# A graph layer's kernel whose edge sort is changed from running sums and picks on VectorE to counts by TensorE, with six chunks instead of five

## The chip, the cores and the metric

The kernel runs on one core of one Trainium2 chip. The metric is the device time of one execution in microseconds (us), the median of three runs. Its engines are TensorE (PE in the rows; PEld is its weight load), VectorE (DVE), ScalarE (ACT), GpSimd (POOL) and SyncE (SP), each with an instruction queue of its own; they wait for one another by semaphores. DMAs are issued from the queues of SP, ACT and POOL.

## The reference

6250 nodes with 128 features, 100,000 edges; everything is float32.

```python
edge_h = concatenate([x[src], edge_embed], axis=1)
edge_m = einsum('ef,of->eo', edge_h, a)
powers = -leaky_relu(edge_m @ a_2[0], negative_slope=0.2)
edge_e = exp(powers)
e_rowsum = segment_sum(edge_e, src)          # 0 becomes 1e-12
h_prime = segment_sum(edge_e[:, None] * edge_m, src)
return h_prime / e_rowsum[:, None]
# around it: h = relu(layernorm(x)); x + layer(h, (src, dst), edge_attr)
```

The order of the edges in src is random, so each edge has to find the sum of its source node.

## The kernel before

The 100,000 edges are 782 tiles of 128 rows. Eight tiles are a group (98 groups), seven groups a round (14 rounds), and `CHUNKS` cuts the rounds into chunks that are sorted one by one. A node belongs to one of 49 windows of 128 nodes (plus one bucket for padding: `BUCKETS` is 50).

Each chunk goes through these stages, in the order that the table `PLAN` writes out by hand for every engine:

1. Sort. For each bucket VectorE makes a mask of the edges in it (`count_bucket`, 50 instructions), sums all masks along the row with one scan (`scan_chunk`), multiplies counts and masks (`mask_counts`), and then, in `rank_chunk`, picks with 25 instructions the count that belongs to each edge and adds the start of its bucket, while ScalarE (`shift_chunk`) does it for the other 25 and TensorE (`half_sums`) adds up all fifty. The result is each edge's row in the sorted order. It also makes the list that says which window each sorted tile belongs to (`table_chunk`).
2. Feed, group by group. SP loads edge rows and a broadcast of the edges' places (`load`, `load_places`; `pass_on` counts the semaphore `landed`). VectorE's `start_group` makes the one-hot of places and of windows (`window_hot`) and dots the edge rows with a vector; TensorE's `look_up` fetches node scores; `end_group` picks and adds them. ScalarE's `scale_rows` takes the exponential and scales the eight tiles. One group is fed ahead of the next: `feed_group(g)` is `end_group(g)` and `start_group(g + 1)`.
3. Scatter. POOL issues an indirect DMA for each tile, which writes its 128 rows to their sorted places in DRAM (`ordered`). Before that, SP has filled this part of DRAM with zeros (`fill`, 3.7 MB for a round; a chunk of n rounds needs n + 1 of them, and POOL waits for the chunk's fills).
4. Pairs. Once all groups of a chunk are scattered, its sorted rows are read back, eight tiles at a step, and TensorE sums them by one-hots (`step`); in the same loops the next chunks' groups are fed.

At the end come the last products and the output. The feed buffer has 14 groups, so SP reloads a slot only after POOL has scattered it.

Ahead of the first feed, node statistics (`node_stats`), ScalarE's relu of the nodes (`node_relu`) and the node scores (`nodes`) have to be done, since every edge looks up a score.

Of the kernel before, what the change touches and what calls it, by code (L numbers as in the profile page):

```python
# [7 lines left out]
ALU = mybir.AluOpType  # L28
# [29 lines left out]
CHUNKS = [2, 4, 4, 3, 1]  # L58
# [6 lines left out]
MAXT = max(CHUNKS) * RT  # L65

# [4 lines left out]
BB = 5  # L71
DVE_HALF, DVE_BUFS, ACT_BUFS = 25, 3, 2
# [19 lines left out]
    ("count", 0), ("stats",), ("scan", 0), ("rank", 0), ("nodes",), ("feed", 0, 2), ("table", 0), ("feed", 2, 3),  # L92
    ("feed", 5, 4, "count", 1), ("self",), ("scan", 1), ("feed", 9, 3, "mask", 1), ("rank", 1), ("feed", 12, 2), ("table", 1), ("feed", 14, 7),
    ("pairs", 0, 0, 3, 21, 4), ("feed", 33, 4, "count", 2), ("scan", 2), ("feed", 37, 3, "mask", 2), ("rank", 2), ("table", 2),
    ("feed", 40, 11),
    ("pairs", 1, 0, 2, 51, 4), ("feed", 59, 4, "count", 3), ("scan", 3), ("feed", 63, 2, "mask", 3), ("rank", 3), ("table", 3),
    ("pairs", 1, 2, 4, 65, 4), ("feed", 73, 2, "count", 4), ("scan", 4), ("feed", 75, 2, "mask", 4), ("rank", 4), ("table", 4),
    ("pairs", 1, 4, 5, 77, 2),
    ("pairs", 2, 0, 4, 79, 4), ("pairs", 2, 4, 5, 95, 3),
    ("pairs", 3, 0, 4, 98, 0), ("pairs", 4, 0, 2, 98, 0),  # L100
]


def blocks_scores(entry):

    return entry[0] in ("scan", "rank") or (entry[0] == "table" and entry[1] > 0)


def fed_by(entry):

    what, *at = entry
    if what == "feed":
        return at[0], at[1]
    if what == "pairs" and at[4]:
        return at[3], (at[2] - at[1]) * at[4]
    return None


def mask_parts(c):

    for what, *at in PLAN:
        if what == "feed" and at[2:] == ["mask", c]:
            return GT * at[1]
    return 1


MASK_PARTS = [mask_parts(c) for c in range(len(CHUNKS))]


def late_lookups():  # L130

    late, sorted_since, last = set(), False, None
    for entry in PLAN:
        if blocks_scores(entry):
            sorted_since = True
        groups = fed_by(entry)
        if groups:
            if sorted_since and last is not None:
                late.add(groups[0])
            sorted_since, last = False, groups  # L140
    return late


LATE = late_lookups()


def stretches(c, r0, r1, g0):

    cuts = {r0, r1} | {r for r in (r1 - 1, CHUNKS[c]) if r0 < r < r1}
    if (c == 0 and r0 == 0) or g0 in LATE:  # L150
        cuts.add(r0 + 1)
    cuts = sorted(cuts)
    return list(zip(cuts, cuts[1:]))


def run_feeds(engine, g0, n, feed_group):
    lo, hi = g0 + (g0 in LATE), g0 + n - 1
    if lo > g0 and n > 1:
        feed_group(g0)
    if hi - lo > 1:  # L160
        with engine.Fori(lo, hi) as g:
            feed_group(g)
    elif hi > lo:
        feed_group(lo)
    feed_group(hi)


def run_pairs(engine, c, r0, r1, g0, per, step, feed_group):

    after = {(j + 1) * RG // per - 1: j for j in range(per)}  # L170
    for lo, hi in stretches(c, r0, r1, g0):
        def body(r):
            for k in range(RG):
                step(c, r, k)
                if k in after:
                    feed_group(g0 - per * r0 + per * r + after[k])
# [17 lines left out]
def gnn_kernel(nc, x, src, edge_attr, a, a_2, out):  # L194
    ctx = ExitStack()
    with ctx:
# [18 lines left out]
        window_hot = sb("window_hot", [P, GT, BUCKETS], BF16)  # L215
        score_parts = sb("score_parts", [P, 3, BUCKETS], BF16)
        score_rest = sb("score_rest", [P, BUCKETS], F32)
        src_row = sb("src_row", [P, TILES], I32)
# [143 lines left out]
        def picks_before(c):  # L362

            return c * DVE_HALF
# [958 lines left out]
```

## Time and profile before

| what | value |
|---|---|
| median of 3 runs | 1145.99 us (1145.43 to 1147.1) |
| the profiled execution: its own time | 1146.8 us |
| its span in the profile | 1145.0 us |
| busy: PE, DVE, ACT, POOL | 603.7, 837.1, 617.7, 768.5 us |
| mean DMA rate | 255 GB/s |

The span is the time from the first to the last instruction that the profiler saw; the execution's own time has 1.8 us more around it. Busy times overlap, and none of them is the whole span: what is slow must be read from what waits for what.

### The profile page before, as it was taken

The page shows a single profiled execution, that of the slowest core. Times are in us where ns is not written, and L with a number is a line of the kernel's source. Part 1 is how long each engine was busy: PE and PEld are TensorE (multiplying, and loading weights), DVE is VectorE, ACT ScalarE, POOL GpSimd, SP SyncE. Part 2 cuts the span into 40 slices and gives each one's busy share as a digit, 9 for nine tenths or more (in the row PEclk, how much of TensorE's full clock was granted, in tenths as well). Part 3 has the DMA queues.
Part 4 walks back from the last instruction along what each step waited for, and adds up shares of the span by engine and source line. Part 5 has one row for each costly group of instructions (what it writes and reads, how often), then busy time and mean ns, then how long its engine had stood idle before and what let it go on. Part 6 is the DMA issues. An engine that isn't in the chain of part 4 may idle for free. (4 is left out here: it accounts for less than half of the span.)

```text
span 1145.0 us, 21979 instructions
## 1 busy us (share of the span) xinstructions
PE 603.7 (53%) x5549; PEld 535.5 (47%) x5550; DVE 837.1 (73%) x3215; ACT 617.7 (54%) x1994; POOL 768.5 (67%) x819
## 2 busy tenths in 40 slices
PE   1422618228663016322754006861878773879997
PEld 0411618227553015321644006751767663777886
DVE  7788894889785696773656596968368954957697
ACT  3625534548664114353645215773459971978775
POOL 2027777677777777777777777777777777777402
PEclk9955759557776557655777557885588975989999
DMA  9999998699873747469787474795649989689634
GB/s 287 370 286 375 373 376 282 168 339 364 301 254 122 256 127 240 114 187 382 235 294 242 144 240 132 260 379 187 223 142 382 304 268 296 176 302 288 246 130 113
DMA packets 203973, 291.59 MB, mean 255 GB/s; under 512 B 19367, under 2 KB 144518, under 8 KB 203750
## 3 DMA queue, kind: packets, MB, share of 16 engines
q1 hardware_dynamic: 160852, 167.63, 46.1%
q10 hardware_dynamic: 18002, 69.95, 17.6%
q0 software_dynamic: 25024, 52.90, 13.1%
q8 instruction: 39, 0.64, 0.2%
q14 instruction: 56, 0.46, 0.1%
HBM read 158.94 MB, written 131.47 MB: 254 GB/s over the span
## 5 line engine op out<-in xcount | busy, mean ns | idle before, releaser
L580 POOL DMA_INDIRECT ordered_rows<-feed,dest x782 | 753.4, 963 | 313.4 <-issue 241.8
L893 PE MATMUL psum<-back,hots 128*128 128x129 f32 x2128 | 331.4, 314 | 37.1 <-DVE hots L1238 26.7
L893 PEld LDWEIGHTS psum<-back,hots 128*128 128x128 f32 x2128 | 296.8, 221 | 75.2 <-issue 73.5
L733 ACT ACTIVATE apart<-lanes,back 128x128 bf16<-128x128 bf16 x504 | 161.3, 389 | 155.5 <-PE psum L893 126.7
L674 ACT ACTIVATE feed<-feed 128x128 f32<-128x128 f32 (+1 forms) x784 | 238.7, 387 | 0.3 <-issue 0.2
L858 PE MATMUL psum<-score_parts,place_hot 128*128 128x50 bf16 x2352 | 99.9, 205 | 256.2 <-DVE place_hot L1127 225.6
L858 PEld LDWEIGHTS psum<-score_parts,place_hot 128*128 128x128 bf16 x2352 | 91.7, 110 | 265.9 <-DVE place_hot L1127 233.3
L1136 DVE SCALAR_TENSOR_TENSOR junk<-feed,psum 128x128 bf16<-128x128 f32 x784 | 181.3, 279 | 0.0
L666 ACT ACTIVATE feed<-leaky 128x8 f32<-128x8 f32 (+2 forms) x98 | 20.4, 208 | 258.6 <-DVE leaky L1161 258.6
L1127 DVE TENSOR_SCALAR place_hot<-place_rows,lane 128x1024 bf16<-128x1024 bf16 (+1 forms) x98 | 50.8, 518 | 141.6 <-SPq L431 140.1
L1238 DVE TENSOR_TENSOR hots<-psum,back 128x512 f32<-128x512 f32 (+1 forms) x133 | 94.4, 710 | 6.5 <-DMA back<-ordered_rows 6.4
L1209 DVE TENSOR_TENSOR acc<-acc,psum 128x387 f32 (+1 forms) x119 | 66.0, 555 | 36.2 <-PE psum L893 23.9
L696 ACT ACTIVATE picked<-sorting,shift 128x224 f32<-128x224 bf16 (+3 forms) x125 | 52.6, 425 | 67.1 <-PE psum L812 45.2
L737 ACT ACTIVATE hots<-apart 128x512 f32<-128x512 bf16 (+1 forms) x133 | 80.8, 607 | 4.2
L1030 DVE SCALAR_TENSOR_TENSOR picked<-sorting,shift 128x224 f32<-128x224 bf16 (+3 forms) x125 | 47.4, 385 | 47.3 <-PE psum L809 45.6
L987 DVE TENSOR_TENSOR_SCAN sorting<-sorting,psum 128x11200 bf16<-128x11200 bf16 (+2 forms) x4 | 70.6, 17653 | 0.1
L880 PE MATMUL psum<-zeros 1*128 1x387 bf16 x105 | 39.3, 374 | 50.0 <-DVE acc L1209 46.0
L1148 DVE TENSOR_TENSOR chosen<-psum,window_hot 128x400 f32<-128x400 f32 x98 | 55.3, 565 | 14.1 <-PE psum L858 12.7
L812 PE MATMUL psum<-picked,ident 128*128 128x224 f32 (+3 forms) x250 | 64.5, 344 | 0.0
L809 PE MATMUL psum<-picked,ident 128*128 128x224 f32 (+3 forms) x250 | 64.3, 343 | 0.0
L1136 DVE DVE_READ_ACCUMULATOR junk<-feed,psum 128x1 f32 x784 | 62.6, 80 | 0.0
L1156 DVE TENSOR_REDUCE zed<-chosen 128x8 f32<-128x408 f32 x98 | 56.6, 578 | 8.0 <-DVE chosen L1148 5.4
(158 smaller groups left out, 652.1 us busy)
## 6 DMA issues: line engine op xcount, KB each, us to landing
ordered_rows<-empty SPq DMA_DIRECT2D x19, 3696.0 KB, 19.3
back<-ordered_rows ACTq DMA_DIRECT2D x123, 528.0 KB, 6.0
feed<-in_edge_attr SPq DMA_DIRECT2D x97, 512.0 KB
place_rows<-places SPq DMA_DIRECT2D x98, 256.0 KB, 4.9
ordered_rows<-feed,dest POOLq DMA_INDIRECT x782
back<-ordered_rows SPq DMA_DIRECT2D x10, 528.0 KB
self_part<-acc ACTq DMA_DIRECT2D x1, 3234.0 KB, 16.5
acc<-in_x SPq DMA_DIRECT2D x4, 768.0 KB, 8.7
```

Of the source, the lines that this page charges most:

```text
L580: pool.indirect_dma_start(out=ordered, out_offset=bass.IndirectOffsetOnAxis(ap=dest[:, n:n + 1], axis=0), in_=feed[:, n * ROW:(n + 1) * RO ...
L674: last = act.activation(emb, emb, ACT.Copy, scale=tags[:, u, PROB:PROB + 1])
L733: act.activation(apart[:, v * P:(v + 1) * P], lanes[:, :], ACT.Abs, bias=tags[:, u, PLACE:PLACE + 1], scale=-1.0).then_inc(apart_done, 1)
L737: act.activation(hots[:, u0 + n:u0 + GT, :].rearrange("p u n -> p (u n)"), apart[:, 0:mine * P], ACT.Relu, bias=1.0, scale=-1.0).then_inc( ...
L809: pe.matmul(ranks(c, SUMS, tiles), ident[:, :], picked[:, k * tiles:(k + 1) * tiles], start=False, stop=False, skip_group_check=True).then ...
L812: pe.matmul(ranks(c, SUMS, tiles), ident[:, :], picked[:, a * tiles:(a + 1) * tiles], start=False, stop=b == DVE_HALF - 1, skip_group_chec ...
L858: last = pe.matmul(bank(SCORES, u * BUCKETS, BUCKETS), place_hot[:, u * P:(u + 1) * P], score_parts[:, part, :], start=part == 0, stop=par ...
L893: last = pe.matmul(psum[:, bass.ds(outs[u], FEAT + 1)], hots[:, hot_buffer(k) * GT + u, :], back[:, n:n + FEAT + 1], start=False, stop=u = ...
L987: done(dve.tensor_tensor_scan(count[:, 0:flat], hot[:, 0:flat], none, 0.0, ALU.add, ALU.max))
L1136: dve.scalar_tensor_tensor(out=junk[:, u, :], in0=feed[:, bass.ds((slot * GT + u) * ROW, FEAT)], scalar=1.0, in1=bank(CONSTS, EDGE_W, FEAT ...
L1209: dve.tensor_tensor(sums[:, 0], sums[:, 0], new[:, 0], ALU.add).then_inc(acc_done, 1)
L1238: dve.tensor_tensor(hots[:, u0:u0 + n, :], bank(CONSTS, LANES, P).rearrange("p (a n) -> p a n", a=1).to_broadcast(shape), tags[:, 0:n, PLA ...
```

## The change

The sort has no scans and no picks any more. `make_hots` compares a group's buckets with the numbers 0 to 49 in one instruction (the same one-hot that `window_hot` was, kept in a ring of 56 groups). `totals` sums them over the partitions on TensorE, one row for each group; `base_sums` and `base_chunk` turn these into the first row of every bucket in every group. When a group is fed, TensorE's `block_ranks` adds up three counts for each of its 8 x 50 places: the base, the tiles of the group before this one, and the partitions before this one. VectorE picks the right one of 50 by a product with the one-hot (`row_parts`) and a sum, and shifts its bits (`rank_rows`). So a group's rows are known as it is fed, and each feed goes through bank SCORES twice: `block_ranks`, `row_parts`, then `look_up`, `end_group`.

There are six chunks, the first with one round instead of two. The node rows' products (`self`) are spread over nine groups. The fills of the first chunk are issued from ScalarE's queue, two instead of three, and no longer stand in SP's.

```diff
-CHUNKS = [2, 4, 4, 3, 1]
+CHUNKS = [1, 3, 4, 3, 2, 1]
 PLAN = [
-    ("count", 0), ("stats",), ("scan", 0), ("rank", 0), ("nodes",), ("feed", 0, 2), ("table", 0), ("feed", 2, 3),
-    ("feed", 5, 4, "count", 1), ("self",), ("scan", 1), ("feed", 9, 3, "mask", 1), ("rank", 1), ("feed", 12, 2), ("table", 1), ("feed", 14, 7),
...
+    ("stats",), ("hots", 0), ("base", 0), ("nodes",), ("feed", 0, 2), ("table", 0), ("feed", 2, 4, "hots", 1), ("base", 1),
+    ("feed", 6, 1), ("table", 1), ("feed", 7, 9, "self"),
+    ("feed", 16, 4, "hots", 2), ("pairs", 0, 0, 2, 20, 3), ("base", 2), ("feed", 26, 2), ("table", 2), ("feed", 28, 4),
...
+    ("pairs", 2, 0, 3, 65, 4), ("base", 5), ("table", 5), ("pairs", 2, 3, 5, 77, 4), ("feed", 85, 1),
+    ("pairs", 3, 0, 4, 86, 3), ("pairs", 4, 0, 3, 98, 0), ("pairs", 5, 0, 2, 98, 0),
 ]
@@ block.sync
-            sp.wait_ge(pool_set, 4)
-            fill(0, 0)
             sp.wait_ge(place_stored, 16 * BLOCKS)
...
-            while fills < CHUNKS[0] + 1:
-                fill(fills, 0)
-                fills += 1
@@ block.scalar
+            for r in range(CHUNKS[0] + 1):
+                act.dma_start(ordered_g[r * RG:(r + 1) * RG, :, :].rearrange("g p r -> p g r"),
+                              empty[:, :, :].to_broadcast([P, RG, GT * ROW])).then_inc(filled[0], 16)
...
-                act.activation(dest[:, bass.ds((g % SLOTS) * GT, GT)], src_row[:, bass.ds(g * GT, GT)], ACT.Copy)
+                act.wait_ge(dest_done, g + 1)
@@ block.tensor
+            def block_ranks(g, c):
+                if isinstance(g, int) and g == FIRST_GROUP[c]:
+                    pe.wait_ge(bases_done, c + 1)
+                if not isinstance(g, int) or g > 0:
+                    pe.wait_ge(chosen_done, g)
+                group = pick[:, bass.ds(g - FIRST_GROUP[c], 1)].to_broadcast([ROWS, P])
+                for part in range(2):
+                    pe.matmul(bank(SCORES, 0, GT * BUCKETS), group,
+                              base_parts[:, c % 2, part:part + 1, :].to_broadcast([ROWS, GT, BUCKETS]),
+                              start=part == 0, stop=False)
+                for u in range(GT - 1):
+                    pe.matmul(bank(SCORES, (u + 1) * BUCKETS, (GT - 1 - u) * BUCKETS), ones_bf[:, :],
+                              hots_of(g, u, 1).to_broadcast([P, GT - 1 - u, BUCKETS]), start=False, stop=False)
+                pe.matmul(bank(SCORES, 0, GT * BUCKETS), below[:, :], hots_of(g, 0, GT).rearrange("p a n -> p (a n)"),
+                          start=False, stop=True).then_inc(rank_ready, 1)
...
             def look_up(g):
                 pe.wait_ge(place_hot_done, g + 1)
+                pe.wait_ge(rank_picked, g + 1)
@@ block.vector
+            def rank_rows(g, u):
+                if u == 0:
+                    dve.wait_ge(rank_picked, g + 1)
+                    dve.tensor_reduce(bits[:, 0, :].bitcast(F32), row_parts[:, :, :], axis=AX_X, op=ALU.add).then_inc(rank_summed, 1)
...
-            def start_group(g, aside=None):
+            def start_group(g, todo=(), c=None, part=None):
...
-                dve.tensor_tensor(window_hot[:, :, :],
...
+                dve.wait_ge(rank_ready, g + 1)
+                dve.tensor_tensor(row_parts[:, :, :], bank(SCORES, 0, GT * BUCKETS).rearrange("p (t w) -> p t w", w=BUCKETS),
+                                  hots_ring[:, bass.ds(g % RING, 1), :].rearrange("p a (t w) -> p (a t) w", w=BUCKETS),
+                                  ALU.mult).then_inc(rank_picked, 1)
+                for h in todo:
+                    make_hots(h, 1)
                 for u in range(GT):
...
-                    if aside:
-                        aside(u)
+                    rank_rows(g, u)
+                    if todo and u == GT // 2 - 1:
+                        add_totals(c, part)
```

VectorE, from the node statistics (`moments`, `rstd`) to the node scores, before:

```order
L1104 RECIPROCAL rstd<-rstd 128x49
L987 SCALAR_TENSOR_TENSOR sorting<-sorting 128x5600
L991 COPY ends<-sorting 128x50
L1001 TENSOR_TENSOR sorting<-sorting 128x2800
L1127 TENSOR_SCALAR place_hot<-place_rows,lane 128x1024
L1130 TENSOR_TENSOR window_hot<-psum,bucket 128x400
L1136 SCALAR_TENSOR_TENSOR junk,chosen<-feed,psum 128x128 x8
L1009 COPY rows_before<-psum 128x51
...
L1030 SCALAR_TENSOR_TENSOR picked<-sorting,shift 128x112 x25
...
L1111 SCALAR_TENSOR_TENSOR back,inv<-acc,node_w 128x128 x49
```

and the same place after:

```order
L1075 RECIPROCAL rstd<-rstd 128x49
L978 TENSOR_TENSOR ring<-psum,bucket 128x2800
L988 TENSOR_REDUCE group_rows<-psum 32x50
...
L1014 TENSOR_TENSOR base_parts<-base,base_parts 7x50
L1120 TENSOR_SCALAR place_hot<-place_rows,lane 128x1024
L1124 TENSOR_TENSOR row_parts<-psum,ring 128x400
...
L1113 TENSOR_TENSOR dest<-bits 128x8
L1130 SCALAR_TENSOR_TENSOR junk,chosen<-feed,psum 128x128 x2
L1082 SCALAR_TENSOR_TENSOR back,inv<-acc,node_w 128x128 x49
```

The scan, the masks, the picks and what follows them are gone; one wide compare, one sum and nine small instructions stand there, and the first group's `start_group` (`place_hot` to the last `junk`) is now the last thing ahead of the node scores. The 50 compares that stood ahead of the statistics are gone too.

VectorE, one group of those that also make the one-hots of the next chunk (groups 3 to 6), after:

```order
L1120 TENSOR_SCALAR place_hot<-place_rows,lane 128x1024
L1124 TENSOR_TENSOR row_parts<-psum,ring 128x400
L978 TENSOR_TENSOR ring<-psum,bucket 128x400 x5
L1130 SCALAR_TENSOR_TENSOR junk,chosen<-feed,psum 128x128
L1098 TENSOR_REDUCE bits<-row_parts 128x8
...
L988 TENSOR_REDUCE more_rows<-psum 32x50
L994 TENSOR_TENSOR group_rows<-group_rows,more_rows 32x50
...
L1113 TENSOR_TENSOR dest<-bits 128x8
```

Before, a group had there `place_hot`, `window_hot`, eight dots (`junk`) and, in some groups, `count_bucket` or `mask_counts` between the dots.

TensorE, one such group, after; before, only the last row stood there:

```order
L806 MATMUL psum<-base_parts,pick 128x400 x2
L811 MATMUL psum<-ring,ones_bf 128x350
L811 MATMUL psum<-ring,ones_bf 128x300
L811 MATMUL psum<-ring,ones_bf 128x250
L811 MATMUL psum<-ring,ones_bf 128x200
L811 MATMUL psum<-ring,ones_bf 128x150
L811 MATMUL psum<-ring,ones_bf 128x100
L811 MATMUL psum<-ring,ones_bf 128x50
L813 MATMUL psum<-ring,below 128x400
L783 MATMUL psum<-ring,slide 32x400 x5
L860 MATMUL psum<-score_parts,place_hot 128x50 x24
```

The ten matmuls of `block_ranks` come ahead of each `look_up`, and the five of `totals` between them in four groups of a chunk.

## Rows read from the trace of the kernel before

**Rows 1.** The page, busy times of the engines and the costliest group.

```profile
PE 603.7 (53%) x5549; PEld 535.5 (47%) x5550; DVE 837.1 (73%) x3215; ACT 617.7 (54%) x1994; POOL 768.5 (67%) x819
...
L580 POOL DMA_INDIRECT ordered_rows<-feed,dest x782 | 753.4, 963 | 313.4 <-issue 241.8 <-ACT feed L674 71.6
```

**Rows 2.** Waits: engine, line, who ended it; total us, times, longest us.

```profile
DVE place_hot L1127 <- SPq L431: 140.1, 31, 20.9
...
POOL ordered_rows L580 <- ACT feed L674: 71.6, 9, 69.2
```

**Rows 3.** Timeline of POOL: start us, us, what [idle before].

```profile
76.98 1.13 POOL L580 DMA_INDIRECT ordered_rows<-feed,dest  x1 [69.20 <-ACT feed L674]
...
205.14 1.14 POOL L580 DMA_INDIRECT ordered_rows<-feed,dest  x1 [6.59 <-issue]
...
1073.61 0.96 POOL L580 DMA_INDIRECT ordered_rows<-feed,dest  x1 [0.30 <-issue]
```

**Rows 4.** The chain of work that ended last: start us, us, what.

```profile
1073.61 3.10 DMA ordered_rows<-feed,dest
1076.85 3.73 DMA back<-ordered_rows
```

**Rows 5.** Timeline of VectorE up to the first scatter.

```profile
8.76 4.98 DVE L978 TENSOR_SCALAR sorting<-bucket 128x112 bf16<-128x112 bf16 x50
...
25.56 11.76 DVE L987 TENSOR_TENSOR_SCAN sorting<-sorting 128x5600 bf16<-128x5600 bf16 x1
...
39.13 0.48 DVE L1127 TENSOR_SCALAR place_hot<-place_rows,lane 128x1024 bf16<-128x1024 bf16 x1
...
41.67 0.20 DVE L1009 COPY rows_before<-psum 128x51 f32<-128x51 f32 x1
...
61.38 0.29 DVE L1111 SCALAR_TENSOR_TENSOR back<-acc,node_w 128x128 bf16<-128x128 f32 x1 [0.23 <-DVE src_row L1047]
...
74.57 0.57 DVE L1148 TENSOR_TENSOR chosen<-psum,window_hot 128x400 f32<-128x400 f32 x1 [1.28 <-PE psum L858]
```

**Rows 6.** Timeline of ScalarE, the relu of the nodes.

```profile
25.05 14.40 ACT L632 ACTIVATE acc<-acc,moments 128x128 f32<-128x128 f32 x49
```

**Rows 7.** Timeline of SP's queue, DMAs of the places.

```profile
19.48 2.94 SPq L394 DMA_DIRECT2D place_rows<-places  x3
...
31.16 0.34 SPq L394 DMA_DIRECT2D place_rows<-places  x1
```

**Rows 8.** DMA queues from 38 to 50 us, while two fills run alone.

```profile
q1 hardware_dynamic: 1196, 4.98, 102.6%
```

**Rows 9.** DMA queues from 532 to 538 us: packets, MB, share.

```profile
q10 hardware_dynamic: 471, 1.78, 73.4%
...
q1 hardware_dynamic: 465, 0.24, 13.2%
```

**Rows 10.** Timeline of VectorE and TensorE in one group's feed.

```profile
75.88 0.48 DVE L1127 TENSOR_SCALAR place_hot<-place_rows,lane 128x1024 bf16<-128x1024 bf16 x1
...
76.27 0.57 DVE L1130 TENSOR_TENSOR window_hot<-psum,bucket 128x400 bf16<-128x400 f32 x1
...
76.41 1.18 PE L858 MATMUL psum<-score_parts,place_hot 128*128 128x50 bf16 x24 [1.88 <-DVE place_hot L1127]
...
76.75 0.28 DVE L1136 SCALAR_TENSOR_TENSOR junk<-feed,psum 128x128 bf16<-128x128 f32 x1
...
78.42 0.57 DVE L1148 TENSOR_TENSOR chosen<-psum,window_hot 128x400 f32<-128x400 f32 x1
```

**Rows 11.** Timeline of VectorE, the first chunk's table from start to next group.

```profile
82.26 0.25 DVE L1055 TENSOR_SCALAR sorting<-pair_no,first_tile 50x168 bf16<-50x168 int16 x1
...
86.24 0.57 DVE L1148 TENSOR_TENSOR chosen<-psum,window_hot 128x400 f32<-128x400 f32 x1 [0.30 <-DVE table L1078]
```

**Rows 12.** Windows: stretch, us, PE, PEld, DVE, ACT, POOL busy, clock, DMA.

```profile
205.00:250.00 45.00, 10.37 (x194) 8.61 (x194) 37.78 (x179) 23.89 (x93) 34.24 (x35) 0.50 0.85 247
860.00:900.00 40.00, 34.35 (x322) 30.10 (x322) 36.02 (x149) 37.14 (x123) 30.55 (x32) 0.83 1.04 363
```

More of the change, by code:

```diff
@@ L97 @@
[L97 to L100, printed above, removed]
-]
[L104 to L116, printed above, removed]
@@ L119, in mask_parts @@
-def mask_parts(c):
-    for what, *at in PLAN:
[L122 to L141, printed above, removed]
@@ new lines, with chunk_of, reads_before @@
+    ("pairs", 2, 0, 3, 65, 4), ("base", 5), ("table", 5), ("pairs", 2, 3, 5, 77, 4), ("feed", 85, 1),
+    ("pairs", 3, 0, 4, 86, 3), ("pairs", 4, 0, 3, 98, 0), ("pairs", 5, 0, 2, 98, 0),
+]
+FIRST_GROUP = [RG * r for r in FIRST]
+def chunk_of(g):
+    return max(c for c in range(len(CHUNKS)) if FIRST_GROUP[c] <= g)
+def reads_before(g):
+    n = 1
+    for what, *at in PLAN:
+        if what == "feed" and at[2:3] == ["hots"]:
+            n += sum(at[0] + j < g for j in range(at[1]))
+    return n
@@ new lines, in parts_to, with run_feeds, share @@
+def parts_to(c):
+    return sum(next((at[1] for what, *at in PLAN if what == "feed" and at[2:] == ["hots", d]), 1) for d in range(c))
+def run_feeds(engine, g0, n, feed_group):
+    hi = g0 + n - 1
+    assert not any(g0 < g <= hi for g in FIRST_GROUP)
+    if n > 2:
+        with engine.Fori(g0, hi) as g:
+            feed_group(g, chunk_of(g0))
+    elif n == 2:
+        feed_group(g0, chunk_of(g0))
+    feed_group(hi, chunk_of(hi + 1))
+def share(total, part, parts):
+    return range(total * part // parts, total * (part + 1) // parts)
@@ L456, in _ @@
                 load(2 * RG + k, k, k)
-                if k % 2 == 0 and fills < FILL_AHEAD + 2:
+                if fills < FILL_AHEAD + 2:
                     fill(fills, fill_chunk[fills])
@@ L498, in _ @@
             sp.dma_start(self_early, own[:, 0:SELF_EARLY, 0:FEAT]).then_inc(final_loaded, 16)
-            for k in range(RG):
-                pass_on(ROUNDS - 1, k, False, last=True)
             def start_chunk(c):
@@ new lines, in totals @@
+            def totals(c, part, parts, g=None):
+                if g is not None:
+                    pe.wait_ge(rank_picked, g + 1)
+                todo = share(CHUNKS[c] * RG, part, parts)
+                for n in todo:
+                    pe.wait_ge(hots_made, FIRST_GROUP[c] + n + 1)
+                    last = pe.matmul(bank(SCORES, 0, GT * BUCKETS, ROWS), slide[:, ROWS - n:2 * ROWS - n],
+                                     hots_of(FIRST_GROUP[c] + n, 0, GT).rearrange("p a n -> p (a n)"),
+                                     start=n == todo[0], stop=n == todo[-1])
+                last.then_inc(totals_done, 1)
```

543 lines of the change are left out of this document (266 added, 277 removed).

## The prediction

> **What bounds the kernel now.** I read the busy times first [rows 1]. No engine is busy for the whole span: VectorE has 73%, POOL 67%. But POOL's 782 scatters have 753.4 us busy and 241.8 us of idle time that nothing released, which is the scatter's own issue: 995.2 us together, 1.27 us a tile, 10.1 us a group of eight. So POOL's row has to be read as full wherever it doesn't wait for data. The waits [rows 2] say that it waited for ScalarE's scaled rows for only 71.6 us, 69.2 of them ahead of the first scatter. The timeline of POOL [rows 3] then shows the whole kernel in three numbers: first scatter at 76.98, last at 1073.61, and one hole (6.59 us idle at 205.14, where the feed came late after the second chunk's sort). The reader is to see an even line of scatters between. After it the chain [rows 4] goes scatter, read-back, last steps, output: 71.4 us from the last scatter's start to the span's end.
>
> The span is therefore 77.0 (start) + 996.6 (scatters, of which 6.3 are the hole: 6.59 against the usual 0.30) + 71.4 (tail) = 1145.0. Only three things can move it: when the first scatter starts, how long POOL is left without data, and the tail. VectorE's 837 us count for nothing by themselves; it even waited 140.1 us for loads that scatters held back [rows 2].
>
> **The start.** Up to 74.57 VectorE works almost without a break, and the first scatter follows 2.4 us after the first group's `chosen` [rows 3, 5]. What goes: the 50 compares (4.98 us), the scan (11.76) with its masks, and the stretch from 41.67 to 61.38 that is base, picks and bits (19.7 us). What comes: one compare of 2800 elements (from 0.57 us for 400, some 3 us), seven matmuls, a sum and nine instructions of about 0.24 us from start to start. VectorE alone would reach the first `start_group` at about 31 us instead of 39.1.
>
> But `start_group` needs the first group's places, which SP loads after it has stored them; and two fills of 3.7 MB now enter by ScalarE's queue as soon as its constants are copied, some 13 us in, where before one fill stood behind the places in the same queue. Two fills have the DMA engines for 18 us: 4.98 MB took 12 us when they ran alone [rows 8]. With two queues at work each gets one packet in turn: 471 of one and 465 of the other in 6 us [rows 9]. The packets of a fill are the large ones, so the node rows, the first edges and the places wait behind nearly the whole 18 us. Before, the place loads were issued at 19.48 [rows 7]; the places were therefore stored by then, and will now be stored at about 38. SP's three place loads and one edge load take 4 us more, so the first group lands at about 42. (Lower bound: nothing is held back, and 31 holds. Upper bound: the last quarter of the node rows, which the statistics need, waits long enough to end ScalarE's relu at 48; before it ended at 39.45 [rows 6], and without any delay it would end 5.4 us earlier, by the compares and one cast. This bound would add 1.8 us.) I take 42, since it follows from bytes and rate alone.
>
> From there: `start_group` is place_hot 0.48, row_parts 0.57, eight dots 1.67 [rows 10] and `rank_rows`, a sum like `zed` and five instructions on eight elements, some 1.4 us: 4.2 us, ready at 46.2. The node scores keep their 49 dots and six casts: 61.38 to 74.57 with the look-up is 13.2 us [rows 5]. So `chosen` of group 0 stands at 59.4 and the first scatter at 61.7: **15.3 us earlier**.
>
> **The early feed.** POOL takes a group each 10.1 us from then on. Before, a group cost VectorE 3.9 us, from 74.57 to 78.42 [rows 5, 10]. Now the loop goes twice between VectorE and TensorE. `block_ranks(g+1)` waits for `chosen(g)`; it streams 2600 columns. The trace has no such matmuls: `look_up` streams 1200 columns in 1.18 us [rows 10], at a granted clock of 0.50, that is 1.2 GHz, in the feed stretch from 205 to 250 us [rows 12]. By columns that makes 2.5 us; at the full clock, half. I take 2.4, since in that stretch and in such a feed PE was at the low level. Of these, 1.2 us lie under `zed`, `leaky` and `place_hot`. One group is then: chosen 0.6, block_ranks 2.5, row_parts 0.6, dots and ranks 3.1: 6.7 us; `look_up` is hidden behind the dots. In the four groups that make the next chunk's one-hots (5.25 groups each, 0.48 us from start to start, and 0.9 us for the totals) it is 10.1. The base costs 2.9 us between groups 5 and 6, and a table, 4.0 us for 168 pairs [rows 11], 4.5 for the first (112 pairs) and 6 for the second (224, in three pieces).
>
> On this point the Trainium skill, TensorE: Matmul & The Clock Gate, Part 1, says that the array starts at half clock and activity releases it to 2.4 GHz. The trace agrees at both ends: 0.50 while PE was busy for 10.4 of 45 us, 0.83 on average while it was busy for 34 of 40 [rows 12]; the feed after will lie between. By the full clock a group would be 5.5 us, which is a rival below.
>
> Counted from `chosen(0)`, group 7's `chosen` comes at 2 x 6.7 + 4.5 (table 0) + 4 x 10.1 + 2.9 (base 1) + 6.7 + 6 (table 1) = 73.9. ScalarE scales it only after the first unit of the spread node rows, which TensorE does behind its next look-up: 9 us from `chosen` instead of 4.4. So group 7 is ready at 83, and POOL, undisturbed, would want it at 2.3 + 7 x 10.1 = 73: it waits **10 us** in all, partly at group 6. From group 8 on a group costs some 7 us, and the lead grows by 3 us a group. The old hole at 205 us (6.3) is gone with the sort that made it.
>
> **Later.** The long sorts that stopped the feed are gone. In the pairs, six groups and eleven steps took 40 us with VectorE busy for 36 [rows 12]; each group gets some 2.5 us more (row_parts takes the place of window_hot; the ranks 1.4, and waits), so 55 us for six, 9.2 each against POOL's 10.1. TensorE's 34.4 becomes 44 to 50. Both still keep pace, with a store of up to 14 groups. I put nothing down for this. The seven steps more (a sixth chunk) lie there too; the second to last chunk has 21 steps instead of 28, so the tail finds TensorE idle, perhaps at the low clock: +1 us. ScalarE loses one small copy a group (of the rows' numbers), which lay hidden behind POOL's 10.1 us and is worth nothing here.
>
> **Sum.** Against the profiled execution's own 1146.8 (span 1145.0 and 1.8 around it): -15.3 - 6.3 + 10 + 1 = -10.6, so 1136.2. That execution is 0.8 above the median of the runs shown, so the median should be 1135.4; I say **1136**.
>
> **Rivals.**
> *The fills hold nothing back.* If the place loads win against them, `chosen(0)` is at 48 and the scatter starts 11 us earlier: 1125. For it: the places are small. Against: the packets in turn [rows 9].
> *The feed runs at the full clock.* 1.2 us less in each of the seven first groups: POOL waits for 2 us instead of 10: 1128. For it: PE has 3.6 us of work in 6.7 instead of 1.2 in 3.9.
> *The double loop is dearer than POOL's pace* (slower). If each of the first seven groups costs 1.4 us more than I say, by semaphores between two engines that I priced low, POOL waits 20 us and all is given back. From there on it is slower; at 2.4 us more, 27 us of waiting, 1153, and groups 8 to 15 with their 9.4 us would barely catch up.
> *The pairs starve POOL* (slower). Some 36 groups are fed in the pairs of chunks 1 and 2, from a store of about 60 us; at 14 us a group instead of 9.2 this store ends, and 20 groups cost 78 - 60 = 18 us: 1154. Against it: the 36 of 40 us above.
> *No change to be seen*: 5 to 10 us more of either loss.
>
> **How the numbers follow.** A measurement of this kernel can tell some 0.2% (2.3 us). My forecast (1130 to 1143) has 0.46; fills without effect 0.12; full clock 0.15; no change 0.08; the dear loop 0.13; starving pairs 0.06. So faster 0.73, same 0.08, slower 0.19. The range goes from 1120 (part of the first rival) to 1150 (part of the third); the likeliest case alone has 1130 to 1143.
>
> **What would show it.** Right: first scatter at 59 to 65 us, first `place_hot` waiting for SP until about 42, POOL idle for some 10 us around its groups 6 and 7 and hardly after, even scatters of 1.27 us, 70 to 73 us behind the last one. Wrong: a first scatter near 50 (fills), no hole (clock), holes in the first fifteen groups beyond 20 us (loop), or holes after 250 us (pairs); and, for all of it, a scatter that is no longer 1.27 us.

## The result, and the profile after

The changed kernel takes 1171.33 us (median of 4 runs, 1170.51 to 1172.76); the kernel before 1146.55 (4 runs). The ratio is 1.0221, 95% interval 1.0206 to 1.0237: **slower** by 24.8 us, where 1136 and faster were forecast. The profiled execution took 1171.56 with a span of 1169.5.

The page of the changed kernel, its busy times and the costliest group (answer to [rows 1]):

```profile
PE 770.8 (66%) x6149; PEld 563.0 (48%) x6150; DVE 835.1 (71%) x3483; ACT 578.4 (49%) x1807; POOL 768.7 (66%) x825
...
L560 POOL DMA_INDIRECT ordered_rows<-feed,dest x782 | 752.5, 962 | 311.0 <-issue 258.5
```

A scatter still costs 0.962 us and its usual 0.30 of idle time. VectorE is as busy as before; TensorE has 167 us more. So the loss lies in waits, and the timeline of POOL (answer to [rows 3]) shows which:

```profile
59.90 1.13 POOL L560 DMA_INDIRECT ordered_rows<-feed,dest  x1 [50.66 <-ACT feed L661]
...
136.65 0.97 POOL L560 DMA_INDIRECT ordered_rows<-feed,dest  x1 [5.59 <-issue]
...
287.05 0.95 POOL L560 DMA_INDIRECT ordered_rows<-feed,dest  x1 [9.07 <-issue]
...
325.63 0.96 POOL L560 DMA_INDIRECT ordered_rows<-feed,dest  x1 [8.59 <-issue]
...
1071.76 0.96 POOL L560 DMA_INDIRECT ordered_rows<-feed,dest  x1 [0.30 <-issue]
```

The reader is to see five numbers here, beside the three of before: a start 17.1 us earlier, the foreseen hole at its foreseen place, two holes in the first chunk's steps that nobody foresaw, and a last scatter that is only 1.9 us earlier. Behind that scatter lie 97.7 us to the span's end, where there were 71.4. "Issue" as the releaser of a hole means only that the profile names none; POOL waited there for rows that ScalarE had not scaled.

What fills the longer end is seen in three views. SP's waits (engine, line, who ended it; us, times, longest):

```profile
SPq L465 <- DVE dest L1113: 40.3, 1, 40.3
...
SPq L467 <- DVE leaky L1157: 6.3, 1, 6.3
```

SP's queue behind them (start us, us):

```profile
1021.64 10.44 SPq L467 DMA_DIRECT2D ring<-in_x  x5
1032.12 1.82 SPq L469 DMA_DIRECT2D ring<-self_part  x1
1034.59 9.27 SPq L478 DMA_DIRECT2D back<-ordered_rows  x5
```

And VectorE's one-hots of two steps that follow one another, the last of the fourth chunk and the first of the fifth:

```profile
1021.53 0.68 DVE L1230 TENSOR_TENSOR hots<-psum,back 128x512 f32<-128x512 f32 x1
...
1046.74 0.69 DVE L1230 TENSOR_TENSOR hots<-psum,back 128x512 f32<-128x512 f32 x1 [22.55 <-DMA back<-ordered_rows]
```

The final loads (node rows and own products for the output) now go into `ring`, which holds the groups' one-hots until the last group is through. So SP waits 46.6 us for the last group, loads, and only then reads back the fifth chunk, whose last scatter was issued at 1003.5 us. From 1047 on, 35 steps run one behind the other, 26 of them behind the last scatter, where before 16 had stood. In the kernel before, the same loads went into `sorting`, waited only for the last table, and were issued long ahead of the tail:

```profile
944.83 10.03 SPq L496 DMA_DIRECT2D sorting<-in_x  x5
```

Against the kernel before, in the prediction's own terms (us):

```
term                        forecast   measured
start                        -15.3      -17.1   (76.98 to 59.90)
old hole at 205 us            -6.3       -6.3   (gone)
early hole, groups 6 and 7   +10         +5.3   (5.59 less the usual 0.30)
first chunk's steps            0        +17.1   (8.77 and 8.29)
tail                          +1        +26.3   (71.4 to 97.7)
pace of the scatters           0         -0.8
span                         -10.6      +24.5   (1145.0 to 1169.5)
```

### The profile page after: what moved, and what is told of

Its sections match the earlier page's. It is cut to its first block, busy times and chain, and to the rows that moved or that the text cites. A ratio compares the mean times of both kernels' runs of the same rounds, so it can differ in the third digit from the quotient of the medians.

```text
span 1169.5 us, 23978 instructions
## 1 busy us (share of the span) xinstructions
PE 770.8 (66%) x6149; PEld 563.0 (48%) x6150; DVE 835.1 (71%) x3483; ACT 578.4 (49%) x1807; POOL 768.7 (66%) x825
## 4 chain that ended last, share of the span: by engine, by line
POOL 30%; PE 15%; issue 12%; DVE 7%; DVEq 1%; DMA 1%; ACT 0%; POOLq 0%; ACTq 0%; SPq 0%
POOL ordered_rows L560 30%; PE psum L900 9%; DVE junk L1130 2%; PE psum L811 2%; PE psum L806 1%; DMA back<-ordered_rows 1%; PE psum L943 1%; DVE ring L978 1%; DVEq L327 1%; DVE acc L1199 1%; PE psum L887 1%; DVE hots L1230 1%; DVE acc L1194 0%; PE psum L860 0%; PE psum L813 0%
## 5 line engine op out<-in xcount | busy, mean ns | idle before, releaser
L900 PE MATMUL psum<-back,hots 128*128 128x129 f32 x2240 | 360.0, 322 | 60.1 <-DVE hots L1230 54.6
L900 PEld LDWEIGHTS psum<-back,hots 128*128 128x128 f32 x2240 | 323.7, 228 | 99.2 <-issue 97.5
L1130 DVE SCALAR_TENSOR_TENSOR junk<-feed,psum 128x128 bf16<-128x128 f32 x784 | 197.9, 278 | 0.8 <-DVE group_rows L988 0.6
L1124 DVE TENSOR_TENSOR row_parts<-psum,ring 128x400 f32<-128x400 f32 x98 | 56.1, 573 | 125.9 <-PE psum L813 125.8
L806 PE MATMUL psum<-base_parts,pick 32*128 32x400 bf16 x196 | 70.0, 449 | 107.7 <-DVE chosen L1143 105.6
L811 PE MATMUL psum<-ring,ones_bf 128*128 (+7 forms) x686 | 109.1, 319 | 0.0
L811 PEld LDWEIGHTS psum<-ring,ones_bf 128*128 128x128 bf16 x686 | 71.4, 121 | 74.0 <-issue 51.7
L1120 DVE TENSOR_SCALAR place_hot<-place_rows,lane 128x1024 bf16<-128x1024 bf16 (+1 forms) x98 | 49.1, 501 | 46.9 <-SPq L402 44.9
L806 PEld LDWEIGHTS psum<-base_parts,pick 32*128 32x128 bf16 (+1 forms) x196 | 11.8, 100 | 122.9 <-issue 61.7
L783 PE MATMUL psum<-ring,slide 128*32 128x400 bf16 x98 | 45.2, 510 | 31.8 <-DVE ring L978 31.6
L1143 DVE TENSOR_TENSOR chosen<-psum,ring 128x400 f32<-128x400 f32 x98 | 55.8, 569 | 11.1 <-issue 7.1
```

Source lines behind the costliest of these rows:

```text
L806: pe.matmul(bank(SCORES, 0, GT * BUCKETS), group, base_parts[:, c % 2, part:part + 1, :].to_broadcast([ROWS, GT, BUCKETS]), start=part == ...
L811: pe.matmul(bank(SCORES, (u + 1) * BUCKETS, (GT - 1 - u) * BUCKETS), ones_bf[:, :], hots_of(g, u, 1).to_broadcast([P, GT - 1 - u, BUCKETS] ...
L900: last = pe.matmul(psum[:, bass.ds(outs[u], FEAT + 1)], hots[:, hot_buffer(k) * GT + u, :], back[:, n:n + FEAT + 1], start=False, stop=u = ...
L1130: dve.scalar_tensor_tensor(out=junk[:, u, :], in0=feed[:, bass.ds((slot * GT + u) * ROW, FEAT)], scalar=1.0, in1=bank(CONSTS, EDGE_W, FEAT ...
```

## The experiments

**Theory A:** the tail is lost in SP's queue, to the order in which loads stand there. **Theory B:** the loop between VectorE and TensorE (ranks, `row_parts`, look-up, `chosen`) has become too long, and feed and steps are late by themselves. All times are medians; each ratio is to the kernel before, with its 95% interval. Short names: R1, R2 and R3 are the first three edits. The kernel before was measured anew beside each batch (medians from 1144.93 to 1147.52), so a difference of microseconds between two batches is uncertain by some 3 us; the ratios are safer.

**R1: loads behind the read-back.**

```
-            sp.wait_ge(leaky_done, GROUPS)
-            sp.wait_ge(dest_done, GROUPS)
...
-            sp.dma_start(self_early, own[:, 0:SELF_EARLY, 0:FEAT]).then_inc(final_loaded, 16)
             start_chunk(LAST - 1)
+            sp.wait_ge(leaky_done, GROUPS)
+            sp.wait_ge(dest_done, GROUPS)
...
+            sp.dma_start(self_early, own[:, 0:SELF_EARLY, 0:FEAT]).then_inc(final_loaded, 16)
```

> SP's six final loads, with their wait for the last group's rows, stand behind the read-back of the second to last chunk instead of ahead of it. Theory A (the tail is lost because that read-back, whose rows were scattered at about 1015 us, waits in SP's queue until 1034 us): its first step starts at 1022 to 1026 us instead of 1046.7, the last scatter stays at 1072 within 2 us, the tail behind it shrinks from 97 to 73 to 78 us, and the kernel takes 1146 to 1152 us, 20 to 25 less than the changed kernel. Theory B (TensorE and VectorE themselves are late with feed and steps, the read-back only follows them): the steps begin no sooner than a few us earlier, and the time stays above 1162 us.

Measured: 1146.82 us, ratio 1.0031 (1.0009 to 1.0052), 24.5 less than the changed kernel (21.8 by the ratios). SP's queue in this run:

```profile
1006.58 7.79 SPq L471 DMA_DIRECT2D back<-ordered_rows  x5
1016.03 15.29 SPq L478 DMA_DIRECT2D ring<-in_x  x5
1031.36 3.06 SPq L480 DMA_DIRECT2D ring<-self_part  x1
```

The read-back is issued 28 us earlier, the fifth chunk's first one-hots stand at 1019.7, right behind the fourth's last (1015.9). The last scatter is at 1072.34, the tail 73.6. Theory A holds for the tail: 24.1 of its 26.3 us are gone.

**R2: the first chunk's steps later.**

```
-    ("feed", 16, 4, "hots", 2), ("pairs", 0, 0, 2, 20, 3), ("base", 2), ("feed", 26, 2), ("table", 2), ("feed", 28, 4),
-    ("feed", 32, 4, "hots", 3), ("pairs", 1, 0, 4, 36, 4), ("base", 3), ("feed", 52, 4), ("table", 3), ("feed", 56, 4),
+    ("feed", 16, 4, "hots", 2), ("base", 2), ("feed", 20, 8), ("table", 2), ("pairs", 0, 0, 2, 28, 3),
+    ("feed", 34, 4, "hots", 3), ("pairs", 1, 0, 4, 38, 4), ("base", 3), ("feed", 54, 2), ("table", 3), ("feed", 56, 4),
```

> Only the order of work is changed: the first chunk's 14 steps come behind group 27 instead of group 19, so that POOL has some 35 us of scaled rows in store when they begin instead of 18.6. If the two holes of POOL at 277 and 316 us (17.1 us) come from that small store, both vanish and the last scatter goes from 1072 to about 1055 us. By theory A the kernel still takes about 1165 to 1171 us, because VectorE and TensorE end the feed no sooner and SP's loads still stand ahead of the read-back. The rival, that the holes set the end, gives 1171 - 17 = 1154 us.

Measured: 1153.64 us, ratio 1.0070 (1.0045 to 1.0095). Both holes are gone, the last scatter is at 1055.96, and the time fell with it by 17.7 us. My expectation of no gain was wrong. VectorE's longest waits from 560 to 700 us, in the changed kernel:

```profile
DVE place_hot L1120 <- SPq L402: 14.8, 4, 8.1
DVE row_parts L1124 <- PE psum L813: 10.4, 11, 1.3
```

and in R2:

```profile
DVE row_parts L1124 <- PE psum L813: 19.4, 16, 2.2
```

In the changed kernel the store was full there, and the feed waited for SP, whose loads wait for scatters to free their slots. SP's wait for scatters in the same stretch, in the changed kernel and then in R2:

```profile
SPq L361 <- DMA ordered_rows<-feed,dest: 90.9, 12, 11.3
```

```profile
SPq L361 <- DMA ordered_rows<-feed,dest: 19.2, 5, 7.1
```

Holes of POOL at 280 and 320 us thus came back some 300 us later as waits of VectorE. Without the holes these waits are not there in that stretch (over the whole span, `place_hot` waits 27.4 us for SP instead of 44.9), and feed and steps end 17 us earlier too. The tail behind the last scatter stays at 96.1.

What made the holes is seen in two queues of the changed kernel. The first step of all has to clear the sums, and VectorE does it between group 20's `start_group` and its `chosen`, for 9.4 us from the first clear's start to the second one's end:

```profile
242.37 1.35 DVE L1213 MEMSET psum<- 128x1548 f32 x1 [0.32 <-issue]
245.30 6.44 DVE L1214 MEMSET acc<- 128x7656 f32 x1 [1.58 <-issue]
251.78 0.69 DVE L1230 TENSOR_TENSOR hots<-psum,back 128x512 f32<-128x512 f32 x1
252.39 0.56 DVE L1143 TENSOR_TENSOR chosen<-psum,ring 128x400 f32<-128x400 f32 x1
```

The kernel before clears them too (at 243.79 and 246.72 us), without a hole of POOL. And ScalarE scales group 21 late (`leaky` of this group ended at 268.15; POOL wanted it at 278.3):

```profile
283.15 0.20 ACT L653 ACTIVATE feed<-leaky 128x8 f32<-128x8 f32 x1
...
283.45 0.40 ACT L661 ACTIVATE feed<-feed 128x128 f32<-128x128 f32 x1
...
283.76 2.14 ACT L661 ACTIVATE feed<-feed 128x128 f32<-128x128 f32 x7
```

In the pairs a group is scaled behind the steps that stand ahead of it in ScalarE's queue: here the scaling begins 15 us after the scores, in the plain feed 0.3 us. A store of 18.6 us (group 19) was down to 3.0 with the next group: its scores came 20.6 us after group 19's, 9.4 of them the clearing, where POOL takes 10.1 for a group, and they waited 8.7 us for ScalarE, where group 19's had waited 3.6. After that these pairs, with three groups in seven steps, fed too slowly: from `chosen` of group 20 to that of group 25 five groups took 70.0 us (252.39 to 322.38), 14.0 each. R2 begins with 34.7 and is down to 2.3 at its lowest. It moves the clearing and the steps together behind a larger store, so how the 17.1 us divide between clearing, late scaling and slow pairs is read from these rows and not tested by a run of its own.

**R3: the third chunk's steps earlier**, behind group 61 instead of 64, with the sorts of the last two chunks inside them.

```
-    ("feed", 60, 2, "hots", 4), ("feed", 62, 2), ("base", 4), ("table", 4), ("feed", 64, 1, "hots", 5),
-    ("pairs", 2, 0, 3, 65, 4), ("base", 5), ("table", 5), ("pairs", 2, 3, 5, 77, 4), ("feed", 85, 1),
+    ("feed", 60, 2),
+    ("pairs", 2, 0, 2, 62, 4), ("feed", 70, 2, "hots", 4), ("base", 4), ("table", 4), ("feed", 72, 1, "hots", 5),
+    ("pairs", 2, 2, 3, 73, 4), ("base", 5), ("table", 5), ("pairs", 2, 3, 5, 77, 4), ("feed", 85, 1),
```

> Only the order of work is changed: the third chunk's 35 steps begin behind group 61 instead of group 64, with the sort of chunks 4 and 5 moved into them. The work is the same; what is used is the time in which VectorE waits for loads with 59 us in store (place_hot waiting for SP, 45 us in all). By theory A with its addition (feed and steps end late because the steps of the third chunk begin late): the last group is fed 15 to 35 us earlier than 1021 us, the final loads no longer hold the read-back back, and the kernel takes 1143 to 1155 us. If TensorE and VectorE are simply full from there on (theory B), the last group is fed less than 8 us earlier and the time stays above 1162 us.

Measured: 1164.57 us, ratio 1.0179 (1.0162 to 1.0196), between the two: the last `place_hot` came 8.7 us earlier (1000.2 instead of 1008.9), and the time is 6.8 less. The steps of the third chunk began at 653.6 instead of 691.4, but ended only at 880.1 instead of 892.7: most of what they won was work that now stood inside them.

**R1 and R2**, and **all three**:

> Only two of the three edits: the final loads behind the read-back, and the first chunk's steps behind group 27. If these are two separate losses (24.5 us in the tail, 17.5 us handed on from the holes), they add up: the last scatter at 1055 to 1057 us, the tail 70 to 76 us, and the kernel takes 1127 to 1134 us, as with all three edits (1131.6), so that the third edit, worth 6.8 us alone, is worth nothing beside them. If the third is a part of its own, the kernel takes 1136 to 1142 us.

> The three edits together. If the start's 17 us are kept (no holes at 277 and 316 us), the last scatter is at 1053 to 1057 us and the tail 71 to 78 us, then the kernel takes 1125 to 1137 us and is faster than the kernel before by 10 to 20 us: the forecast of 1136 us would be right for the sort itself, and wrong only for the order in which the steps and loads were put. If the double trip between VectorE and TensorE in each group is what costs (theory B), it stays above 1150 us.

Measured: 1129.76 us, ratio 0.9878 (0.9847 to 0.9909), with R1 and R2; 1131.55, ratio 0.9893 (0.9870 to 0.9916), with all three. In the first the last scatter is at 1055.18 and the tail 72.5, in the second 1054.97 and 69.2 (in a profiled execution of 1125.93, 5.6 under its median). So the tail and the holes are two separate losses that add up (24.5 and 17.7; 41.6 together; by the ratios 21.8, 17.3 and 39.3), R3 is worth nothing beside them, and the rest of the change brings at least what the forecast said. All further runs stand on the kernel with all three edits (1131.55).

**The ranks done twice**, to price a microsecond in the loop:

```
+                for _ in range(2):
                     for part in range(2):
...
                     for u in range(GT - 1):
...
+                    last = pe.matmul(bank(SCORES, 0, GT * BUCKETS), below[:, :], hots_of(g, 0, GT).rearrange("p a n -> p (a n)"),
+                                     start=False, stop=True)
+                last.then_inc(rank_ready, 1)
```

> On the kernel with all three edits (1131.6 us): each group's ten matmuls of block_ranks are done twice, the second time from an empty bank, so the result is the same; TensorE gets 1.3 to 2.6 us more per group, between the two steps on VectorE. If the loop between VectorE and TensorE is full in the pairs (from 649 us to the last group's feed at about 987 us, 36 groups, with VectorE's row_parts waiting 119 us for block_ranks over the whole span), each of these groups gets 1.5 to 2.6 us longer, the last group is fed 55 to 95 us later, and the kernel takes 1175 to 1230 us. If the pairs have the slack that the forecast named (9.2 us a group against POOL's 10.1, with 14 groups in store), the time stays within 10 us of 1131.6.

Measured: 1267.13 us, ratio 1.1066 (1.1034 to 1.1099): 135.6 more, 1.38 for each of the 98 groups and beyond the expected bound. POOL has holes from group 1 on, but none from group 9 to 28 and from group 51 to 72. VectorE's wait for the ranks, first with all three edits, then in this run:

```profile
DVE row_parts L1125 <- PE psum L814: 119.4, 85, 4.4
```

```profile
DVE row_parts L1127 <- PE psum L815: 290.7, 96, 5.4
```

From one `place_hot` to the next, a plain group went from 6.8 to 9.2 us, still under POOL's 10.1; a group that also makes one-hots from 9.4 to 11.8; and 15 groups in the second chunk's steps from 150.2 us to 176.0 (one-hots of its first step to those of its last), 10.0 to 11.7 each. So the loop has slack in the plain feed and none in the one-hot groups and the steps, which already go at about POOL's pace. Theory B is true for those stretches, but the loop alone didn't make the kernel slower.

**Step first:** in the pairs a step and a group's feed one behind the other, as before the change.

```
             # VectorE
-                if g is not None:
-                    end_group(g)
                 dve.wait_ge(back_sem[k], 16 * (STEP_ROUND[c] + r + 1))
...
+                if g is not None:
+                    end_group(g)
                 if g is not None and (not isinstance(g, int) or g < GROUPS - 1):
                     start_group(g + 1)
             # TensorE
-                if g is not None and (not isinstance(g, int) or g < GROUPS - 1):
-                    block_ranks(g + 1, of)
...
                 if g is not None and (not isinstance(g, int) or g < GROUPS - 1):
+                    block_ranks(g + 1, of)
                     look_up(g + 1)
```

> On the kernel with all three edits: in the pairs a step and a group's feed stand one behind the other again, as before the change, instead of interleaved (VectorE: end of one group, one-hots of the step, start of the next; TensorE: ranks, step, look-up). If the interleaving is what hides the double trip, VectorE then waits 2.5 us for the ranks and 1.2 us for the look-up in each of 56 groups fed in pairs, and the kernel takes 1150 to 1200 us. Rival: the order inside a pair is worth nothing because TensorE is the one that is full; then the time stays within 8 us of 1131.6.

Measured: 1279.17 us, ratio 1.1152 (1.1132 to 1.1171): 147.6 more, more than expected. VectorE's wait for the ranks:

```profile
DVE row_parts L1124 <- PE psum L814: 293.3, 93, 6.7
```

It grew by 174 us over the whole span; 54 groups are fed in pairs. The interleaved order is a part of the change that the account ahead of the prediction doesn't name and to which the prediction gave no number; it carries the pairs.

**A bank of its own** for the ranks of groups 0 to 20 (bank 5 of PSUM, the memory that this kernel's matmuls write in eight banks; the steps use it only later; TensorE's wait for `chosen` moves from the ranks to the look-up):

```
+            return 5 if isinstance(g, int) and g <= APART_TO else SCORES
-                    pe.wait_ge(chosen_done, g)
+                    pe.wait_ge(*((rank_picked, g) if rank_bank(g) != SCORES else (chosen_done, g)))
```

> On the kernel with all three edits: for groups 0 to 20 the ranks stand in a PSUM bank of their own (one that the steps use only later), so block_ranks of the next group need not wait until chosen of this group has read the shared bank. If that shared bank is what makes a group of the early feed 6.6 us instead of 3.9, a group takes 4.0 to 5.2 us, POOL's early hole (5.2 us beyond its pace at 129.6 us) shrinks to under 2 us, and the kernel takes 1125 to 1129 us. Rival: the matmuls of block_ranks themselves, not their place, set the group's time; then a group stays above 6 us, and nothing changes by more than 2 us.

Measured: 1127.79 us, ratio 0.9852 (0.9825 to 0.9878). The early hole is gone, and the last scatter is 2.7 us earlier (1052.28). Groups that also make one-hots took 8.0 to 8.7 us instead of 9.4. One plain group took 4.7 us (`place_hot` at 120.3 and 125.0) instead of 6.7; in the longest row of plain groups with such a bank (groups 21 to 26 in the run after next) it is 5.8 instead of 6.8. So the shared bank, which puts a group's two trips strictly one behind the other, costs a group some 1 us, less than the 1.4 to 2.6 us that were expected.

**Fills behind the places:**

```
             # ScalarE
-            for r in range(CHUNKS[0] + 1):
-                act.dma_start(ordered_g[r * RG:(r + 1) * RG, :, :].rearrange("g p r -> p g r"),
-                              empty[:, :, :].to_broadcast([P, RG, GT * ROW])).then_inc(filled[0], 16)
             # SP, behind the first three place loads
             load(1, 1, 1)
+            for r in range(CHUNKS[0] + 1):
+                fill(r, 0)
```

> On the kernel with all three edits: the first chunk's two fills (3.7 MB each) are issued by SP behind the places' first loads instead of by ScalarE at 12 us. If they are what holds the stored places back until 37.5 us, as the forecast's first term has it, the first place_hot comes at 29 to 33 us instead of 40.4, the first scatter at 50 to 55 us instead of 59.4 (not before the two fills have landed), and the kernel takes 1122 to 1128 us. Rival: the places wait for something else (the node rows, the first edges); then place_hot stays within 3 us of 40 us.

Measured: 1129.61 us, ratio 0.9852 (0.9833 to 0.9872). SP's queue and VectorE's first `place_hot`:

```profile
19.27 1.29 SPq L368 DMA_DIRECT2D place_rows<-places  x3
20.61 0.43 SPq L362 DMA_DIRECT2D feed<-in_edge_attr  x1
21.09 4.63 SPq L383 DMA_DIRECT2D ordered_rows<-empty  x2
```

```profile
28.93 0.47 DVE L1120 TENSOR_SCALAR place_hot<-place_rows,lane 128x1024 bf16<-128x1024 bf16 x1
```

The same two places in the changed kernel:

```profile
37.46 1.29 SPq L367 DMA_DIRECT2D place_rows<-places  x3
```

```profile
40.90 0.49 DVE L1120 TENSOR_SCALAR place_hot<-place_rows,lane 128x1024 bf16<-128x1024 bf16 x1 [11.85 <-SPq L402]
```

So it was the fills that held the places back. The first scatter comes at 50.16, 9.2 us earlier, but the last at 1055.70: holes of 1.4, 6.2, 4.0 and 2.9 us (groups 1, 7, 11 and 32) give all of it back, since the feed can't follow; the 1122 to 1128 us that were expected are missed.

**Bank and fills together**, with the bank for all groups ahead of the first step:

> The three edits of order and loads, a PSUM bank of their own for the ranks of all groups fed ahead of the first step, and the first chunk's fills behind the places. If the start's further 9.2 us were given back in the early feed only because it is bound by the double trip over one bank, the first scatter is at 50 to 51 us and the last between 1043 and 1049 us: 1117 to 1123 us. Against it stand the groups that are scaled late behind the spread node rows (group 11, 1.2 us in store already with the first scatter at 59.8 us) and those in the first chunk's steps (group 32, 1.2 us): if these two places bind, the last scatter stays at 1050 to 1053 us and the kernel takes 1124 to 1128 us.

Measured: 1127.18 us, ratio 0.9822 (0.9801 to 0.9844), in the second case's range and no better than the bank alone; the holes are 0.8 us at group 1, 1.6 at group 7, 1.5 at group 10 and 6.7 at group 11, where ScalarE scales behind the spread node rows, and the last scatter is at 1053.77. Group 32, the other place that was named, has no hole.

**A new order on top of it:**

```
-    ("feed", 7, 9, "self"),
-    ("feed", 16, 4, "hots", 2), ("base", 2), ("feed", 20, 8), ("table", 2), ("pairs", 0, 0, 2, 28, 3),
-    ("feed", 34, 4, "hots", 3), ("pairs", 1, 0, 4, 38, 4), ("base", 3), ("feed", 54, 2), ("table", 3), ("feed", 56, 4),
+    ("feed", 7, 9), ("feed", 16, 4, "hots", 2), ("base", 2), ("feed", 20, 8, "self"), ("table", 2),
+    ("pairs", 0, 0, 2, 28, 6), ("feed", 40, 4, "hots", 3), ("base", 3), ("table", 3), ("pairs", 1, 0, 4, 44, 4),
```

> As the run with bank and fills, with the node rows spread over groups 20 to 27 instead of 7 to 15, and six groups instead of three in each seven steps of the first chunk (2.3 steps with each group become 1.2). If the remaining holes are only those two places, where ScalarE or the steps take more than 10.1 us a group while the store is small, no hole of more than 2 us is left, the last scatter is at 1042 to 1046 us, the tail 69 to 73 us, and the kernel takes 1113 to 1120 us. If TensorE and VectorE are late with the steps from 640 us on instead, the last scatter is early and the tail grows by as much: 1124 to 1130 us.

Measured: 1122.05 us, ratio 0.9770 (0.9737 to 0.9804): the lowest median of all, 2.3% below the kernel before (the interval reaches from 2.0 to 2.6%), and 2 us above what was expected. One hole of more than 1 us is left (4.0 us at group 7, 123 us), the last scatter is at 1046.54, but the tail has grown to 76.7: the last step of the fifth chunk begins only at 1058, 11.6 us behind the last scatter, where it was 5.3 with all three edits.

## Why the prediction was wrong

*The start* was right, place by place: `place_hot` was forecast for 42 us and stood at 40.9, the first scatter for 61.7 and stood at 59.9. The run with the fills behind the places shows the cause as well: with them out of the way `place_hot` stands at 28.9 (the lower bound's 31), and the scatter starts at 50.16 (the rival's 50.7). The sentence of the forecast that went by the packets of two queues in turn is one that the Trainium skill, DMA: Bandwidth & Descriptors, Queues, rings and completion order, states too (each engine goes round the queues that have work, packet by packet); the trace agrees in the packets of [rows 9] (471 of one queue, 465 of the other), and what it cost here are place loads at 37.5 us beside fills and at 19.3 ahead of them.

*The early feed* was right in its mechanism and twice too large in the hole: 5.3 us instead of 10. `block_ranks` was forecast with 2.4 us at the low level; in TensorE's timeline it takes 2.45 from its first matmul's start to its last one's end:

```profile
93.35 0.84 PE L806 MATMUL psum<-base_parts,pick 32*128 32x400 bf16 x2 [0.67 <-DVE chosen L1143]
94.12 1.35 PE L811 MATMUL psum<-ring,ones_bf 128*128 128x350 bf16 x7
95.29 0.51 PE L813 MATMUL psum<-ring,below 128*128 128x400 bf16 x1
```

A plain group took 6.1 to 6.7 us (forecast 6.7), one that also makes one-hots 9.4 to 9.5 (10.1), so that group 7 was ready at 135.5, not at 142.4.

*"Both still keep pace, with a store of up to 14 groups. I put nothing down for this."* This step failed, first term: the price per group, 9.2 us, is near what 15 groups in the second chunk's steps took (414.45 to 561.27, 9.8 each), but it was applied to pairs of another kind. It came from a stretch with 1.8 steps for each group [rows 12]; from group 20 to 25 there are 2.4, and a group takes 14.0. And the store there was 18.6 us, not 14 groups' worth, and two things that the prediction left out took 15.6 us of it with the first group: VectorE's clearing of the sums, and the later scaling by ScalarE. That is the rival *the pairs starve POOL* with its 14 us a group, to which I gave 0.06, in the first chunk instead of the second: 17.1 us of holes, and R2 gives 17.7 back without touching a single instruction of a group.

*"... so the tail finds TensorE idle, perhaps at the low clock: +1 us."* This step failed, second term, and it cost most. The price was set by TensorE's state, and SP's queue was not read: the loads stood ahead of `start_chunk(LAST - 1)` before as well, but their wait for the last table has become a wait for the last group's `leaky` and `dest`; these two lines stand in the whole diff, in the part that the excerpt leaves out. Before, the loads had been issued at 944.83. TensorE was indeed idle, for 23 us, but waiting. R1 leaves a tail of 73.6, and R1 with R2 one of 72.5, 1.1 more than before: with the loads out of the way the +1 would have held.

*The rivals.* That the fills hold nothing back and that the feed runs at the full clock are both refuted by rows. The *dear loop* named the right danger at the wrong place: semaphores cost no more than I said, and the early feed caught up; but in the one-hot groups and the steps the loop runs so close to POOL's pace that a dearer group costs time at once (the ranks done twice). With order and loads put right, the kernel takes 1130 to 1132 us, at the lower end of the forecast's own range of 1130 to 1143, some 5 us below its 1136 because the early hole was half as large and the start 1.8 us earlier: the terms of the sort were sound but for that hole, those on what else the change moved were not.

## What to carry to other kernels

When an edit changes which buffer a late load writes into, follow that load's wait through its queue to what stands behind it: here two new waits on SP cost more than the whole sort won. A price per group holds only for the mix of work in which it was measured, and a store is what is ready for the consumer, not what the producer has computed; one-off work that stands where the store is small, such as the clearing here, has to be priced against it. Where a hole doesn't seem to be on the path that sets the end, look for a later place at which the producer waits for the consumer: there the hole is paid.

## What the runs showed of the hardware

The granted clock of a stretch did not tell at what speed its matmuls went. Columns as in [rows 12], first the changed kernel, then the run with the new order:

```profile
60.00:120.00 60.00, 34.72 (x263) 17.06 (x261) 48.39 (x228) 18.32 (x66) 45.67 (x48) 1.00 1.02 358
```

```profile
60.00:120.00 60.00, 35.55 (x246) 17.14 (x246) 51.84 (x241) 17.56 (x63) 45.17 (x47) 0.50 1.04 368
```

By this column the first ran at 2.4 GHz and the second at 1.2. But the same matmul, `below` with 400 columns, took 0.51 us in both (95.29 above; 83.78 in the new order). The faster kind is seen in the changed kernel among the spread node rows, where the matmuls had followed one another without a gap from 137.16 to 142.86 us:

```profile
147.09 0.51 PE L806 MATMUL psum<-base_parts,pick 32*128 32x400 bf16 x2 [0.59 <-DVE chosen L1143]
147.54 0.79 PE L811 MATMUL psum<-ring,ones_bf 128*128 128x350 bf16 x7
148.17 0.33 PE L813 MATMUL psum<-ring,below 128*128 128x400 bf16 x1
```

There the ranks take 1.41 us instead of 2.45, and the seven matmuls of `ones_bf`, 1400 columns, take 0.63 us from start to the next one's start instead of 1.17. So the early feed did run at the low level, as the prediction had taken it, although its row of the clock says 1.00. Why it says so is left open; durations of one kind of matmul decide. The sentence in the prediction from the Trainium skill, TensorE: Matmul & The Clock Gate, Part 1 (half clock at first, released by activity), agrees with the durations: 0.51 in the early feed, with its gaps between matmuls, and 0.33 among the node rows.
